# Feed-forward tiles that load x1 turned in place of turning it on TensorE

## The edit

In the attention, VectorE's block transpose turns every 32x32 block of a chunk's x1 (it stays where it is, only its inside is turned), and SyncE stores the result to a second DRAM tensor, x1_blocks. The feed-forward tiles get two loads: x1 as before (for the residual only), and xt from x1_blocks, with the blocks put in place by the addresses of the load, in pieces of 128 elements (512 bytes) and 256 KB a tile. The transposes on TensorE and ScalarE's copies of them out of PSUM are gone. The order of features in xt differs from before, and W and the adapters' first factor are reordered to fit on the host.

```diff
--- before
+++ after
@@ feed_forward
-            pe.wait_ge(xt_copied, 2 * pair + 2)
+            for p in range(2):
+                pe.wait_ge(xt_in[2 * m + p], 16 * (i + 1))
...
-                                   xt[2 * m + p][:, k, :], start=(k == 0), stop=(k == KB - 1))
+                                   xt[2 * m + p][:, :, k, :], start=(k == 0), stop=(k == KB - 1))
...
-                if k == TURN_AT and turn_next:
-                    turn(*turn_next)
...
-        pe.wait_ge(b_lo_done, 2)
-        turn(0, 0, True)
-        layer_rows(0)
-        layer_rows(1)
-        pe.wait_ge(row_done, 1)
-        turn(0, 1, True)
-        layer_rows(2)
-        layer_rows(3)
+        for k in range(KB):
+            layer_rows(k)
...
-            act.wait_ge(x1_turned, n + 1)
+            act.wait_ge(xt_in[q], 16 * (i + 1))
             if not first:
                 act.wait_ge(f_done, n - 3)
-            nc.scalar.activation(xt[q][:, :, :], xt_ps[p][:, :, :], ACT.Copy).then_inc(xt_copied, 1)
-            act.wait_ge(xt_copied, n + 1)
-            nc.scalar.activation(xt_hi[q][:, :, :], xt[q][:, :, :], ACT.Copy).then_inc(xt_hi_done, 1)
+            nc.scalar.activation(in_token_order(xt_hi[q]), xt[q], ACT.Copy).then_inc(xt_hi_done, 1)
...
         def load(n, q):
+            act.dma_start(xt[q].rearrange("p a k s -> p a (k s)"),
+                          block_rows(n)).then_inc(xt_in[q], 16)
             act.dma_start(x1[q], scratch["x1"][bass.ds(n * P, P), :]).then_inc(x1_in[q], 16)
...
+    def block_rows(n):
+
+        return scratch["x1_blocks"][bass.ds(n * P, P), :].rearrange("(a s) (b x) -> (s b) a x", a=BT, b=BT)
...
-            nc.vector.tensor_tensor(xt_lo[q][:, :, :], xt[q][:, :, :], xt_hi[q][:, :, :].bitcast(F32), ALU.subtract)\
+            nc.vector.tensor_tensor(in_token_order(xt_lo[q]), xt[q], in_token_order(xt_hi[q]).bitcast(F32), ALU.subtract)\
@@ attend_and_feed, SyncE
                 sp.dma_start(x_slice(scratch["x1"], c), x_out[:, :, :]).then_inc(x_stored, 16)
+                sp.wait_ge(x_blocked, c + 1)
+                sp.dma_start(scratch["x1_blocks"][bass.ds(c * CT, CT), :].rearrange("(t p) n -> p t n", p=P), x_in[:, :, :])                    .then_inc(blocks_stored, 16)
...
-            def load_x(c):
+            def load_x(c, first):
 
+                if not first:
+                    sp.wait_ge(blocks_stored, 16 * c)
                 sp.dma_start(x_in[:, :, :], x_slice(x_rows, c)).then_inc(x_loaded, 16)
...
                 for q in range(RING):
                     sp.dma_start(feed["x1"][q], scratch["x1"][q * P:(q + 1) * P, :]).then_inc(feed["x1_in"][q], 16)
+                sp.wait_ge(c_bank, 2 * NC)
+                sp.wait_ge(blocks_stored, 32)
+                for q in range(RING):
+                    sp.dma_start(feed["xt"][q].rearrange("p a k s -> p a (k s)"),
+                                 scratch["x1_blocks"][q * P:(q + 1) * P, :].rearrange("(a s) (b x) -> (s b) a x", a=BT, b=BT))\
+                        .then_inc(feed["xt_in"][q], 16)
@@ attend_and_feed, VectorE
+            def block_turns(c):
+
+                dve.wait_ge(x_added, 2 * c + 2)
+                nc.vector.transpose(x_in[:, :, :].rearrange("p t n -> p (t n)"), x_out[:, :, :].rearrange("p t n -> p (t n)"))\
+                    .then_inc(x_blocked, 1)
...
                 residual(c - 1, 1, first)
                 shift(c, 1)
+                block_turns(c - 1)
```

More of the change, by code:

```diff
@@ L516, in feed_forward @@
 def feed_forward(nc, f, scratch, out):
-    TURN_AT = 2
     out_rows = out.rearrange("b s n -> (b s) n")
-    xt, xt_hi, xt_lo, x1, y = f["xt"], f["xt_hi"], f["xt_lo"], f["x1"], f["y"]
-    xt_ps, h_ps, f_ps = f["xt_ps"], f["h_ps"], f["f_ps"]
+    xt_in, xt, xt_hi, xt_lo, x1, y = f["xt_in"], f["xt"], f["xt_hi"], f["xt_lo"], f["x1"], f["y"]
+    h_ps, f_ps = f["h_ps"], f["f_ps"]
     slots, mask, adapters, lora_a = f["slots"], f["mask"], f["adapters"], f["lora_a"]
     x1_in, b_rows_in, y_out = f["x1_in"], f["b_rows_in"], f["y_out"]
-    x1_turned, xt_copied, xt_hi_done, xt_lo_done = f["x1_turned"], f["xt_copied"], f["xt_hi_done"], f["xt_lo_done"]
+    xt_hi_done, xt_lo_done = f["xt_hi_done"], f["xt_lo_done"]
     a_ordered, h_done, h_masked, h_hi_done = f["a_ordered"], f["h_done"], f["h_masked"], f["h_hi_done"]
@@ L527, in feed_forward, with in_token_order @@
     f_done, y_done = f["f_done"], f["y_done"]
-    const_in, b_stored, ones_set, bias_done, adapters_in, b_ordered, fc_lo_done, b_lo_done, row_done, x_stored = (
+    const_in, b_stored, ones_set, bias_done, adapters_in, b_ordered, fc_lo_done, b_lo_done, out_done, x_stored, blocks_stored = (
         f["consts"][name] for name in ("const_in", "b_stored", "ones_set", "bias_done", "adapters_in", "b_ordered",
-                                       "fc_lo_done", "b_lo_done", "row_done", "x_stored"))
+                                       "fc_lo_done", "b_lo_done", "out_done", "x_stored", "blocks_stored"))
+    def block_rows(n):
+        return scratch["x1_blocks"][bass.ds(n * P, P), :].rearrange("(a s) (b x) -> (s b) a x", a=BT, b=BT)
+    def in_token_order(a):
+        return a.rearrange("p k (a s) -> p a k s", a=BT)
     def feed_sync(sp):
@@ L605, in adapt, with layer @@
                     mm = pe.matmul(h_ps[m][64 * p:64 * p + 64, :], lora_a[2 * m + p][:, k, :, :],
-                                   xt[2 * m + p][:, k, :], start=(k == 0), stop=(k == KB - 1))
+                                   xt[2 * m + p][:, :, k, :], start=(k == 0), stop=(k == KB - 1))
             mm.then_inc(h_done, 1)
-        def layer(i, q, first, turn_next):
+        def layer(i, q, first):
             n, p = RING * i + q, q % 2
@@ L627, in layer, with body @@
                 .then_inc(f_done, 1)
-        def body(i, first, last=False):
+        def body(i, first):
             for m in range(2):
@@ L633, in body @@
                 for p in range(2):
-                    following = (i, 2 + p, first) if m == 0 else None if last else (i + 1, p, False)
-                    layer(i, 2 * m + p, first, following)
-        pe.wait_ge(b_lo_done, 2)
-        turn(0, 0, True)
-        layer_rows(0)
-        layer_rows(1)
-        pe.wait_ge(row_done, 1)
-        turn(0, 1, True)
-        layer_rows(2)
-        layer_rows(3)
+                    layer(i, 2 * m + p, first)
+        for k in range(KB):
+            layer_rows(k)
         pe.wait_ge(b_lo_done, 4)
@@ L649, in feed_pe @@
         body(0, True)
-        with pe.Fori(1, NT // RING - 1) as i:
+        with pe.Fori(1, NT // RING) as i:
             body(i, False)
-        body(NT // RING - 1, False, True)
     def feed_act(act, layer_hi):
         def step(i, q, first):
-            n, p = RING * i + q, q % 2
-            act.wait_ge(x1_turned, n + 1)
+            n = RING * i + q
+            act.wait_ge(xt_in[q], 16 * (i + 1))
             if not first:
                 act.wait_ge(f_done, n - 3)
-            nc.scalar.activation(xt[q][:, :, :], xt_ps[p][:, :, :], ACT.Copy).then_inc(xt_copied, 1)
-            act.wait_ge(xt_copied, n + 1)
-            nc.scalar.activation(xt_hi[q][:, :, :], xt[q][:, :, :], ACT.Copy).then_inc(xt_hi_done, 1)
+            nc.scalar.activation(in_token_order(xt_hi[q]), xt[q], ACT.Copy).then_inc(xt_hi_done, 1)
         def double(i, q):
@@ L700, in body @@
                         exchange(RING * i + q, q, not last)
+        act.wait_ge(out_done, 4 * NC)
         step(0, 0, True)
@@ L706, in feed_act @@
         act.wait_ge(x_stored, 16 * NC)
+        act.wait_ge(blocks_stored, 16 * NC)
         body(0, True)
@@ L746, in finish @@
             dve.wait_ge(f_done, n + 1)
+            dve.wait_ge(x1_in[q], 16 * (i + 1))
             if not first:
@@ L830, in attend_and_feed @@
         x_added = sem("x_added")
+        x_blocked = sem("x_blocked")
+        blocks_stored = sem("blocks_stored")
         packed = sb("packed", [P, D], I32)
@@ L867, in attend_and_feed @@
             "h_own": [rot_b[0][0:64, 0, p * P:(p + 1) * P] for p in range(2)],
-            "xt": [blocks(a[:, x * D:(x + 1) * D]) for a in (soft, probs[:, :, :, :].rearrange("p a b c -> p (a b c)"))
+            "xt": [a[:, x * D:(x + 1) * D].rearrange("p (a k s) -> p a k s", a=BT, k=KB) for a in (soft, probs[:, :, :, :].rearrange("p a b c -> p (a b c)"))
                    for x in range(2)],
@@ L875, in attend_and_feed @@
             "adapters": heads_flat[1].rearrange("p (s n) -> p s n", s=NSLOT),
-            "xt_ps": [blocks(q_banks[1]), blocks(q_banks[0])],
             "h_ps": [q_banks[2 + m][:, 0:P] for m in range(2)], "f_ps": s_bank,
             "slots": slots, "mask": mask, "ident": ident,
-            "x1_in": [sem(f"x1_in{i}") for i in range(RING)], "b_rows_in": [sem(f"b_rows_in{i}") for i in range(RING)],
+            "xt_in": [sem(f"xt_in{i}") for i in range(RING)], "x1_in": [sem(f"x1_in{i}") for i in range(RING)], "b_rows_in": [sem(f"b_rows_in{i}") for i in range(RING)],
```

(26 more changed lines are left out.)

## The computation

```python
x = x + attention(cond(x, weights[itok_B_0_15]))           # 32 heads, per sequence of 32 tokens
h = x @ W.T + b + 2 * (x @ lora_As[slot]) @ lora_Bs[slot]  # slot = itok_B_0_23, one for each sequence
x = x + h @ dequantised_weights + bias                     # 4-bit weights, 512 x 512
```

## Baseline

| | |
|---|---|
| time, median of 3 runs (lowest, highest) | 1077.98 us (1076.22, 1078.39) |
| profiled execution: its own time, its span | 1076.29 us, 1074.5 us |
| busy over the span: PE, DVE, ACT, POOL | 98%, 65%, 39%, 23% |
| PE busy, window 400 to 550 us (attention) | 149.27 of 150 us |
| DVE busy, window 400 to 550 us | 103.13 of 150 us |
| PE busy, window 920 to 960 us (feed-forward begins) | 36.97 of 40 us |
| PE busy, window 1000 to 1040 us (feed-forward) | 39.89 of 40 us |
| DMA in that window | busy share 0.61, 176 GB/s |
| granted TensorE clock, both 400 to 550 and 1000 to 1040 us | 1.00 |

### One profiled run, no edit

How to read it: one execution, slowest core, us unless ns; L and a number is a source line. 1 busy time by engine, 2 the same in 40 slices (tenths; PEclk the granted TensorE clock), 3 DMA queues, 4 the chain that set the end, 5 groups by cost and what they waited for, 6 DMA issues and landing times.

```text
span 1074.5 us, 23739 instructions
## 1 busy us (share of the span) xinstructions
PE 1049.5 (98%) x7824; PEld 874.1 (81%) x7824; DVE 702.1 (65%) x1126; ACT 417.1 (39%) x748; POOL 249.8 (23%) x398
## 2 busy tenths in 40 slices
PE   9999978999999999999999999999999999999998
PEld 7888867888888888888888888888888877777776
DVE  5666766777676666767666676767566775545554
ACT  5666642323333333333333333333233233344442
POOL 3333243111222111122221111222111224022220
PEclk9999989999999999999999999999999999999999
DMA  8877342131313233131323323132322344366664
GB/s 314 287 261 272 112 104 81 49 94 50 90 50 103 71 93 100 49 90 49 95 63 110 90 59 90 49 90 57 108 80 78 87 114 143 116 182 177 180 186 136
DMA packets 80185, 123.84 MB, mean 115 GB/s; under 512 B 24093, under 2 KB 39970, under 8 KB 77970
## 3 DMA queue, kind: packets, MB, share of 16 engines
q1 hardware_dynamic: 61810, 94.22, 29.3%
q10 hardware_dynamic: 17792, 28.72, 9.6%
q0 software_dynamic: 544, 0.41, 0.1%
HBM read 64.57 MB, written 25.17 MB: 84 GB/s over the span
## 4 chain that ended last, share of the span: by engine, by line
PE 70%; SPq 9%; DVE 6%; POOL 5%; issue 4%; DMA 4%; ACT 1%; ACTq 0%; POOLq 0%; DVEq 0%
PE o_ps L1120 8%; SPq L967 8%; PE o_ps L1121 8%; PE o_ps L1124 8%; PE s_ps L1089 5%; POOL rot L1350 5%; DMA heads<-rot 3%; PE bank L1073 3%; PE bank L1072 3%; PE bank L1071 3%; PE bank L1070 3%; PE bank L1069 3%; PE s_ps L618 3%; PE s_ps L620 2%; PE s_ps L619 2%
## 5 line engine op out<-in xcount | busy, mean ns | idle before, releaser
L1350 POOL TENSOR_TENSOR rot<-rot_a,rot_b 128x512 f32<-128x512 f32 x96 | 151.7, 1581 | 588.0 <-DVE rot_b L1431 581.4
L1120 PE MATMUL o_ps<-n_hi,c_hi 128*128 128x512 f32 x512 | 205.3, 401 | 1.3 <-ACT c_hi L1287 1.3
L1121 PE MATMUL o_ps<-n_lo,c_hi 128*128 128x512 f32 x512 | 201.3, 393 | 0.0
L1475 DVE TENSOR_TENSOR c_lo<-bank,c_hi 128x1024 fp32r<-128x1024 f32 x64 | 78.4, 1225 | 154.7 <-ACT c_hi L1287 154.7
L1069 PE MATMUL bank<-q_split,w_hi 128*128 128x256 f32 x512 | 145.4, 284 | 0.1
L1072 PE MATMUL bank<-q_split,w 128*128 128x256 f32 x512 | 144.9, 283 | 0.0
L1071 PE MATMUL bank<-q_split,w_hi 128*128 128x256 f32 x512 | 144.9, 283 | 0.0
L1070 PE MATMUL bank<-q_split,w_lo 128*128 128x256 f32 x512 | 144.9, 283 | 0.0
L1073 PE MATMUL bank<-q_split,w 128*128 128x256 f32 x512 | 144.9, 283 | 0.0
L1124 PE MATMUL o_ps<-n_hi,c_lo 128*128 128x512 f32 x512 | 131.3, 389 | 0.0
L1261 ACT ACTIVATE heads<-bank 64x512 f32<-64x512 f32 x128 | 75.8, 592 | 130.9 <-PE bank L1073 123.2
(11 more groups left out here) (172 smaller groups left out, 1807.0 us busy)
## 6 DMA issues: line engine op xcount, KB each, us to landing
heads<-rot SPq DMA_DIRECT2D x352, 64.0 KB, 2.0
heads<-rot ACTq DMA_DIRECT2D x160, 64.0 KB, 2.1
up<-in_up_rows SPq DMA_DIRECT2D x8, 1024.0 KB, 4.9
wo<-in_wo_rows SPq DMA_DIRECT2D x8, 1024.0 KB, 7.4
x_res<-in_x SPq DMA_DIRECT2D x16, 512.0 KB, 4.0
s_x<-x_out SPq DMA_DIRECT2D x16, 512.0 KB, 3.1
out<-heads ACTq DMA_DIRECT2D x32, 256.0 KB, 3.7
x_in<-in_x_cols SPq DMA_DIRECT2D x15, 512.0 KB, 7.0
```

The costliest lines, as they stand in the source:

```text
L1120: pe.matmul(o_ps[:, tl, :], c_hi[:, j, toks], w["n_hi"][:, n, :], start=(n == 0), stop=False)
L1121: pe.matmul(o_ps[:, tl, :], c_hi[:, j, toks], w["n_lo"][:, n, :], start=False, stop=False)
L1350: nc.gpsimd.tensor_tensor(rot[:, :, g, :], rot_a[g % 2][:, :, :], rot_b[g % 2][:, :, :], ALU.add).then_inc(rope_added, 1)
L1475: nc.vector.tensor_tensor(view(c_lo), weighed[:, :, tl, :, :], view(c_hi).bitcast(F32), ALU.subtract).then_inc(c_lo_done, 1)
```

## Timing with the edit

Slower: a run takes 2.0% more time than it did.

| | time, median (lowest, highest) | runs | ratio to before (95% interval) |
|---|---|---|---|
| before | 1078.18 us (1076.22, 1078.60) | 4 | |
| changed | 1099.68 us (1094.55, 1103.23) | 4 | 1.0196 (1.0160 to 1.0232) |

What follows compares the result with a forecast made beforehand. TensorE was taken to bound attention and feed-forward. Up to 19.6 us back, less 0 to 2 us for block transposes, as little for the second store and 5.5 us of waiting, left about 13 us: 1077.98 - 13 = 1065 us, range 1057 to 1075.

Steps and rivals of the forecast that it cites:

- TensorE bounds both stages.: Attention and feed-forward: TensorE is the bound, busy 149.27 of 150 us and 39.89 of 40 us.
- Transposes give back 0.55 us a tile, 17.6 us in all.: TensorE: removing a tile's four transposes saves 0.55 us, over 32 tiles 17.6 us.
- Some 2 us of the idle time where the feed-forward begins may go.: Start of the feed-forward: TensorE idles about 3 us, partly for a load a transpose wants early; some 2 us may go.
- The block transposes cost 0 to 2 us, as they stand behind the last work of a chunk on an engine with a third of its time free.: Attention, VectorE: one block transpose of about 1.24 us for each of 16 chunks, expected to cost 0 to 2 us.
- The second store costs little.: Attention: the added second store was expected to cost as little as the block transposes, 0 to 2 us.
- About 0.4 us of waiting for each of 14 pairs, 5.5 us in all.: Feed-forward: two loads sharing a queue with store and gather, and less ring slack, add about 0.4 us a pair, 5.5 us.
- The other side, 1089 us, by slow 512-byte pieces.: Feed-forward: slow loads make the ring wait 0.9 us at each of 32 tiles, ending about 1089 us; chance of slower 0.11.

## Looking back

### Why the prediction was wrong

The measured time is 1099.68 us, 21.5 us over the kernel before. The forecast was 1065 us, 13 us under it.

**The main cause is the loop of ScalarE's queue in the feed-forward, which the added loads made longer than TensorE's work.** Without the later 28 loads of turned tiles the kernel took 1074.34 us, 25.3 us less. With the same 28 loads sent to a buffer that nothing reads it took 1098.03 us, so nearly all of the cost is there although no tile waits for them. ScalarE issues the transfers of two tiles, waits for the adapter gather that it issued last (a load of adapter rows picked by the data, 3.85 us from issue to landing in one round), and comes to the next two tiles only then. In the traces this round took 9.59 us on average in the changed kernel and 8.06 us without the 28 loads, while TensorE's work on two tiles needs 7.59 us. Of the 1.53 us between the two rounds 1.2 us are issuing (5.33 against 4.14 us) and 0.3 us are waiting. An added load costs 0.40 us to issue and lengthens the issue of the next from 0.34 to 0.47 us. With the unread loads cut from 256 KB to 16 KB each the kernel still took 1091.55 us. Its issues were longer than those of the changed kernel (5.97 us a round) and its landings shorter, so the 17.2 us over 1074.34 us are no clean price of the issues. Before the change the round could close in about 8.0 us (an estimate from the traces: 3.87 us of issuing, 3.85 us of landing, 0.25 us to the next issue), against 8.84 us for TensorE. It was hidden by 0.8 us, less than the change put on it.

The terms of the two traces add up as follows. TensorE was given back 19.9 us (1.4 us up to the first pair of tiles, 1.0 us in it and 17.5 us in the 14 pairs behind, which took 8.84 us each and now need 7.59 us). Added were 9.7 us in the attention and 28.6 us of pairs longer than TensorE's own work. That makes 18.4 us, and the spans differ by 18.3 us. The forecast had 19.6 us back, 0 to 2 us in the attention and 5.5 us of waiting.

Step by step:

- *"TensorE bounds both stages."* True of the kernel before, but not what mattered. A second loop, ScalarE's, stood about 0.8 us a pair behind it (some 8.0 against 8.84 us), and with the added loads it set the pace. Without the later turned loads the pairs took 8.05 us and not 7.59 us, and there the chain of waits went mostly through the adapter gathers of SyncE's queue, so a third loop stands close by. The prediction read the busy share of ScalarE (39%) as time to spare. Issues and waits for landings are not counted in it.
- *Transposes give back 0.55 us a tile, 17.6 us in all.* The size was right: an undisturbed pair became 1.02 us shorter, 0.51 us a tile. Without the later loads the kernel gained on the one before (1074.34 against 1077.14 us) while still paying for the slower attention.
- *Some 2 us of the idle time where the feed-forward begins may go.* Little of it went: from the last weighing of the attention to the first pair of tiles the traces differ by 1.4 us, of which some 1.0 us is the transposes of two tiles, and TensorE stood idle ahead of that pair for 1.68 us where it had been 1.72 us.
- *The block transposes cost 0 to 2 us, as they stand behind the last work of a chunk on an engine with a third of its time free.* They cost 9.7 us in the trace. Taken away, they gave back 7.6 us up to the last weighing in that run's trace and 12.1 us between the medians, which also hold the scatter of the feed-forward. Their length was forecast rightly (1.24 us). The place was judged by the busy share of a 150 us window, where the idle time just there was 0.18 us and the rope products of the next chunk, with GpSimd's sums and SyncE's placement behind them, waited. With the same transposes put behind those products, where VectorE waits 5 us for ScalarE, the kernel took 1090.92 us, 8.8 us less, and its attention ended as early as before the change (its last weighing on TensorE began at 894.45 us, before at 894.66 us).
- *The second store costs little.* Right: without the transposes but with this store TensorE was busy for 149.34 of 150 us in the attention, and before for 149.27 us.
- *About 0.4 us of waiting for each of 14 pairs, 5.5 us in all.* This is the step that failed worst. The pairs took 9.63 us against the 7.59 us that TensorE needs, 28.6 us in all. It was also wrong in kind: the prediction named the queue that the two loads share with store and gather, but charged only the landing of the turned loads and left out the round of issues and a landing that ScalarE must finish before it issues again. In the trace TensorE often does wait for turned loads, as ahead of 957.59 us (3.24 us). That they land late because ScalarE comes late to issue them follows from the unread loads, which cost as much (1098.03 us).
- *The other side, 1089 us, by slow 512-byte pieces.* The side was right and the cause wrong, so that it came nearer than the forecast is luck. Loaded as whole rows of 2 KB the kernel took 1096.52 us, 3.2 us less with overlapping intervals, and a pair took 9.61 us. The Trainium skill, "DMA: Bandwidth & Descriptors", under "Specifications", gives 512 bytes as the smallest transfer that reaches line rate. The trace agrees: landing in 3.2 to 3.4 us for these pieces, 3.6 us for the rows of 2 KB.

Handing the turned loads to SyncE's queue gave back 6.0 us only (1093.66 us): that queue then took 4.07 us a tile, ScalarE's issues fell to 4.05 us a round, but its waits for landings grew. Issuing the gather ahead of the loads gave back 5.6 us (1094.11 us), with ScalarE then waiting for the turned loads. The Trainium skill, "DMA: Bandwidth & Descriptors", under "Issuing engines are not separate DMA queues", says that issuing from several engines saves only the sequencer's time for it, "which is usually small relative to the DMA itself". Here an issue of 0.40 us is small beside a landing of 3.3 us too, yet in a closed loop each adds its whole length to the round: 1.2 us for the two added loads of a pair of tiles.

What stays open: how the 25.3 us divide exactly between issues and bytes. The medians can't tell, since the two kernels with unread loads have a wait of their own and other issue times, and the profiled runs differ by 19.5 us of the 25.3. Open is also what delays the landings when SyncE issues the turned loads, and whether a queue order exists in which the change gains. A kernel with the block transposes moved and a shorter loop together was not run.

### What to carry to other kernels

- When work is taken from the bounding engine, look for the closed loop that comes next: follow one queue from an issue to the same issue a round later, add issues and the landing it must wait for, and compare that sum with the bound. A busy share of 39% says nothing on it. There can be more than one such loop, as there was here.
- A DMA issue is work of the engine that issues it, in its program order. Before adding one to a queue, ask what waits behind it. A transfer that the same engine must await gives it most time when it is issued well ahead of that wait. That alone may give little: with the gather issued first the kernel won 5.6 us, as ScalarE then waited for another landing.
- Where an added instruction is put is judged by the idle time at that very place (0.18 us against more than 5 us here), and by what the next instruction releases.

### What the runs showed of the hardware

TensorE's clock fell after some of the waits that the change brought in. Windows of 4 us of PE alone in the changed kernel (columns: busy us with instructions, granted clock, DMA share, GB/s):

```profile
952.00:956.00 4.00, 2.35 (x11) 1.00 0.94 271
956.00:960.00 4.00, 2.41 (x17) 0.55 0.66 210
960.00:964.00 4.00, 4.00 (x12) 0.59 0.83 251
```

TensorE had worked without a break from 940 to 954 us, then waited 3.24 us for a turned load, and ran the next matmuls near half clock (the level of 1.2 GHz): their starts are 0.43 us apart in the timeline (960.09, 960.52, 960.94 us) and not 0.23 us. The windows of the feed-forward show three such spells. By their granted clocks they took 3.4, 1.7 and 1.7 us of full-speed work, for instance (1 - 0.55) x 4 + (1 - 0.59) x 4 = 3.4 us here, part of it in time that TensorE would have waited anyway. In the same stage before, the windows between 916 and 1072 us all had 1.00. The Trainium skill, "TensorE: Matmul & The Clock Gate", under "What's actually happening", describes a gate with two levels set by how busy the engine has lately been. The trace agrees with both levels and with the idle time ahead of the fall. Not every such wait was followed by one: after TensorE had waited 3.16 us for the turned load until 1053.73 us, the windows around it kept 1.00 and the next matmuls started 0.23 us apart (1055.09, 1055.32, 1055.55 us).

The times of the changed kernel scatter more than those of the kernel before: 8.7 us between the lowest and the highest of four runs against 2.4 us. With small unread loads it was 0.9 us, but without the later turned loads 6.4 us over ten runs. No run was made on the cause, and it stays open.
